# Layer 3 expert blocks: the expert's weights as the stationary operand, gathered per block

### Which function is being tuned?

```python
E, D, F = 8, 128, 512
up   = x @ (wv[e] * sv[e])          # D -> F, sv: one scale per column of F
gate = gelu_tanh(x @ (w[e] * s[e])) # D -> F, s: one scale per column of F
y    = (gate * up) @ (w1[e] * s1[e])# F -> D, s1: one scale per column of D
```

### What was edited?

The block's own expert weights are gathered from DRAM by GpSimd with an indirect DMA, wv, w and the scale column of w in one row per partition (3 buffers of 128 x 1028 float32); only w1 stays in SBUF. In the two first products the weights are stationary and xT moves, 128 columns in four parts each, so that the product comes out turned and its transposes and their copy go. The scale s is applied by the gelu, now in four parts; sv and s1 are both multiplied into w1 during the attention stage.

```diff
     # sort_dve
+        if s["rows"] is not None:
+            tt(s["rows"][:], bidf[:], rk("row8").to_broadcast([P, NBLK]), ALU.add)
     # attention_pool: before, 24 multiplications of wv, w, w1 by their scales
-            for k in scales_at(h, (10, 13, 19)):
-                wt, n, e = SCALES[k]
-                G.wait_ge(sc_load[k % 2], 32 * (k // 2 + 1))
-                G.tensor_tensor(wt[:, e, :], wt[:, e, :], scb[:, k % 2, :], ALU.mult).then_inc(sc_done, 1)
+            if (e := batch_at(h, 10)) is not None:
...
+                G.tensor_tensor(W1[:, e, :], W1[:, e, :], scb[:, e % 2, :], ALU.mult).then_inc(sc_done, 1)
+            if (e := batch_at(h, 19)) is not None:
...
+                G.tensor_tensor(own, own, svc[:, e * HC:(e + 1) * HC].unsqueeze(2).to_broadcast([P, HC, D]), ALU.mult
+                                ).then_inc(sc_done, 1)
     # buffers
-    vyT = [sb(f"vyT{k}", [P, HC, P], c=ph4) for k in range(2)]
+    vw = [sb(f"vw{k}", [P, 2 * T + HC], c=ph4) for k in range(3)]
     # moe3_pe
-                if i >= 4:
-                    PE.wait_ge(y_c, i - 3)
                 PE.transpose(bank[0][:, 0:P], xb[i % 4][:, 0:D], ident[:]).then_inc(xT_m, 1)
...
                 expert[j] = PE.value_load(bid[0:1, j:j + 1], min_val=0, max_val=NE - 1)
                 PE.wait_ge(xT_c, j + 1)
+                PE.wait_ge(vw_load[j % 3], 16 * (j // 3 + 1))
                 if j >= 1:
                     PE.wait_ge(vy_c, j)
-                own = bass.ds(expert[j], 1)
-                mm(bank[2][:], xT[j % 2][:], WB3[:, own, :].rearrange("p a n -> p (a n)")).then_inc(gate_m, 1)
-                mm(bank[1][:], xT[j % 2][:], WA3[:, own, :].rearrange("p a n -> p (a n)")).then_inc(up_m, 1)
+                for at, dst, done in ((T, bank[2], gate_m), (0, bank[1], up_m)):
+                    for f in range(HC):
+                        last = mm(dst[:, f * P:(f + 1) * P], vw[j % 3][:, at + f * P:at + (f + 1) * P], xT[j % 2][:])
+                    last.then_inc(done, 1)
...
-                turned(bank[3], lambda q: vy[j % 2][:, q * P:(q + 1) * P]).then_inc(vyT_m, 1)
...
-                    last = mm(bank[0][:, P:2 * P], vyT[j % 2][:, f, :],
-                              WC3[:, own, f * D:(f + 1) * D].rearrange("p a n -> p (a n)"),
+                    last = mm(bank[3][:, 0:P], vy[j % 2][:, f * P:(f + 1) * P],
+                              W1[:, own, f * D:(f + 1) * D].rearrange("p a n -> p (a n)"),
                               start=(f == 0), stop=(f == HC - 1))
     # moe3_act
-                A.activation(ge[j % 2][:], bank[2][:], ACT.Gelu_apprx_tanh).then_inc(ge_c, 1)
+                for f in range(HC):
+                    own = slice(f * P, (f + 1) * P)
+                    last = A.activation(ge[j % 2][:, own], bank[2][:, own], ACT.Gelu_apprx_tanh,
+                                        scale=vw[j % 3][:, 2 * T + f:2 * T + f + 1])
+                last.then_inc(ge_c, 1)
...
-                A.copy(vyT[j % 2][:].rearrange("p f n -> p (f n)"), bank[3][:]).then_inc(vyT_c, 1)
     # moe3_pool
+        def weights(i):
+            G.indirect_dma_start(vw[i % 3][:], None, vw_all,
+                                 bass.IndirectOffsetOnAxis(ap=vw_rows[:, i:i + 1], axis=0)).then_inc(vw_load[i % 3], 16)
...
         for i in range(NTT):
+            if i == 8:
+                G.wait_ge(*r6.at("bid", 0))
+                for k in range(3):
+                    weights(k)
...
-        for j in range(NBLK):
+        for i in range(3, NBLK + 4):
+            if i < NBLK:
+                G.wait_ge(up_m, i - 2)
+                G.wait_ge(ge_c, i - 2)
+                weights(i)
+            j = i - 4
...
```

More of the change, by code:

```diff
@@ L439, in build @@
     sort0 |= {"ev": r0, "XE": XE0, "logits": (lg0, NQ), "lg_bank": bank[4], "rank_bank": bank[5], "ranks": ranks0,
-              "exp": exp0, "slot": slot0, "bid": bid0, "bidf": bidf0, "gate": gate0}
+              "exp": exp0, "slot": slot0, "bid": bid0, "rows": None, "bidf": bidf0, "gate": gate0}
     GAP, SORT_AT, FIRST = 12, 46, 208
@@ L920, in build @@
     fence(dve2)
-    W3 = [sb(n, [P, NE, T]) for n in ("wv", "w", "w1")]
+    W1 = sb("w1", [P, NE, T])
+    svc = sb("svc", [P, NE * HC])
     XE = sb("XE", [P, NTT, D + 2])
@@ L964, in build @@
     S.dma_start(cosk[:], a["rope_k"].rearrange("p (c n) -> p c n", c=2)).then_inc(*w2_sem.one(16))
+    S.dma_start(svc[:], a["l3_svc"]).then_inc(*w2_sem.one(16))
     va_zero, va_ready, qs_zero = sem("attn_va_zero"), sem("attn_va_ready"), sem("attn_qs_zero")
@@ L1263, in attention_dve @@
                 xf3(b)
-    SCALES = [(wt, n, e) for wt, n in zip(W3, ("l3_sv", "l3_s", "l3_s1")) for e in range(NE)]
     sc_load = [sem(f"scale_load{k}") for k in range(2)]
     sc_done = sem("scale_done")
[L1269 to L1273, removed]
     def attention_pool():
@@ L1282, in attention_pool @@
                 rstd3(b)
-            for k in scales_at(h, (10, 13, 19)):
-                wt, n, e = SCALES[k]
-                G.wait_ge(sc_load[k % 2], 32 * (k // 2 + 1))
-                G.tensor_tensor(wt[:, e, :], wt[:, e, :], scb[:, k % 2, :], ALU.mult).then_inc(sc_done, 1)
+            if (e := batch_at(h, 10)) is not None:
+                if e == 0:
+                    G.wait_ge(*w2_sem.now())
+                G.wait_ge(sc_load[e % 2], 32 * (e // 2 + 1))
+                G.tensor_tensor(W1[:, e, :], W1[:, e, :], scb[:, e % 2, :], ALU.mult).then_inc(sc_done, 1)
+            if (e := batch_at(h, 19)) is not None:
+                G.wait_ge(sc_done, 2 * e + 1)
+                own = W1[:, e, :].rearrange("p (c d) -> p c d", c=HC)
+                G.tensor_tensor(own, own, svc[:, e * HC:(e + 1) * HC].unsqueeze(2).to_broadcast([P, HC, D]), ALU.mult
+                                ).then_inc(sc_done, 1)
             if (b := batch_at(h, -36)) is not None:
@@ L1345, in attention_sp @@
                                     ).then_inc(bd_load, 16)
[L1346 to L1352, removed]
+            if (e := batch_at(h, 5)) is not None:
+                if e >= 2:
+                    S.wait_ge(sc_done, 2 * (e - 2) + 1)
+                S.dma_start(W1[:, e, :], a["l3_w1"][:, e, :]).then_inc(sc_load[e % 2], 16)
+                S.dma_start(scb[:, e % 2, :], a["l3_s1"][e:e + 1].to_broadcast([P, T])).then_inc(sc_load[e % 2], 16)
             if (b := batch_at(h, -15)) is not None:
@@ L1415, in build @@
         eng.wait_ge(x2_done, NB)
-        eng.wait_ge(sc_done, len(SCALES))
+        eng.wait_ge(sc_done, 2 * NE)
     ph4 = ExitStack()
@@ L1438, in build @@
     vy = [sb(f"vy{k}", [P, T], c=ph4) for k in range(2)]
-    vyT = [sb(f"vyT{k}", [P, HC, P], c=ph4) for k in range(2)]
+    vw = [sb(f"vw{k}", [P, 2 * T + HC], c=ph4) for k in range(3)]
+    vw_rows = sb("vw_rows", [P, NBLK], U32, c=ph4)
     yb = [sb(f"yb{k}", [P, D], c=ph4) for k in range(YR)]
@@ L1459, in build @@
     sort3 |= {"ev": r6, "XE": XE, "logits": (lg6, NB), "lg_bank": bank[2], "rank_bank": bank[5], "ranks": ranks6,
-              "exp": exp6, "slot": slot, "bid": bid, "bidf": bidf, "gate": gate}
+              "exp": exp6, "slot": slot, "bid": bid, "rows": vw_rows, "bidf": bidf, "gate": gate}
     selm, ee = sort3["selm"], sort3["ee"]
@@ L1519, in build @@
     XB, YB = 16 * (NBLK // 4), 16 * (NBLK // YR)
-    xT_m, xT_c, gate_m, up_m, vyT_m, vyT_c, y_m, y_c, ge_c, vy_c, di_c, di_x = (
-        sem(f"moe3_{n}") for n in ("xT", "xT_kept", "gate", "up", "vyT", "vyT_kept", "y", "y_kept", "gelu", "vy",
+    vw_load = [sem(f"moe3_weights{k}") for k in range(3)]
+    vw_all = a["l3_vw"].rearrange("p e n -> (p e) n")
+    xT_m, xT_c, gate_m, up_m, y_m, y_c, ge_c, vy_c, di_c, di_x = (
+        sem(f"moe3_{n}") for n in ("xT", "xT_kept", "gate", "up", "y", "y_kept", "gelu", "vy",
                                    "dest", "dest_x"))
@@ L1534, in build @@
         + tuple(f"s{l}" for l in LANES))
-    WA3, WB3, WC3 = W3
     def mixer_pe(g):
@@ L1690, in moe3_pe @@
         expert = {}
-        for i in range(NBLK + 3):
+        for i in range(NBLK + 2):
             if i < NBLK:
@@ L1702, in moe3_pe @@
                 PE.wait_ge(xT_c, j + 1)
+                PE.wait_ge(vw_load[j % 3], 16 * (j // 3 + 1))
                 if j >= 1:
                     PE.wait_ge(vy_c, j)
-                own = bass.ds(expert[j], 1)
-                mm(bank[2][:], xT[j % 2][:], WB3[:, own, :].rearrange("p a n -> p (a n)")).then_inc(gate_m, 1)
-                mm(bank[1][:], xT[j % 2][:], WA3[:, own, :].rearrange("p a n -> p (a n)")).then_inc(up_m, 1)
+                for at, dst, done in ((T, bank[2], gate_m), (0, bank[1], up_m)):
+                    for f in range(HC):
+                        last = mm(dst[:, f * P:(f + 1) * P], vw[j % 3][:, at + f * P:at + (f + 1) * P], xT[j % 2][:])
+                    last.then_inc(done, 1)
             j = i - 2
-            if 0 <= j < NBLK:
+            if j >= 0:
                 PE.wait_ge(vy_c, j + 1)
                 if j >= 1:
```

(26 more changed lines are left out.)

### What does the profiler show before the change?

How to read it: one execution, slowest core, us unless ns; L and a number is a source line. 1 busy time by engine, 2 the same in 40 slices (tenths; PEclk the granted TensorE clock), 3 DMA queues, 4 the chain that set the end, 5 groups by cost and what they waited for, 6 DMA issues and landing times.

```text
span 1587.9 us, 22121 instructions
## 1 busy us (share of the span) xinstructions
PE 1187.9 (75%) x6178; PEld 651.0 (41%) x6178; DVE 922.4 (58%) x2507; ACT 731.0 (46%) x1903; POOL 498.6 (31%) x478
## 2 busy tenths in 40 slices
PE   4201999965945878888888888867679989888970
PEld 3100777752422424424334333353135545545550
DVE  5642777767366688778778776544533343534214
ACT  4442666652310376666666665503223453343434
POOL 1275344414014343333433430217711121111120
PEclk7555999985965699979879886757789999999995
DMA  9411122230004133323332331001110001001005
GB/s 327 152 53 52 53 59 59 56 116 29 24 27 113 21 105 93 62 97 64 96 102 38 110 88 41 8 14 49 51 32 23 26 26 28 26 24 27 21 24 159
DMA packets 74211, 102.14 MB, mean 64 GB/s; under 512 B 15368, under 2 KB 52912, under 8 KB 73648
## 3 DMA queue, kind: packets, MB, share of 16 engines
q1 hardware_dynamic: 63744, 80.14, 18.6%
q0 software_dynamic: 9344, 20.07, 3.8%
q10 hardware_dynamic: 1008, 0.51, 0.1%
HBM read 71.32 MB, written 30.29 MB: 64 GB/s over the span
## 4 chain that ended last, share of the span: by engine, by line
PE 52%; DVE 18%; POOL 10%; issue 9%; ACT 7%; DMA 3%; SPq 1%; POOLq 0%; ACTq 0%; DVEq 0%
PE bank L101 47%; DVE qmax L1207 5%; POOL x_scr L1798 4%; POOL x_scr L659 4%; PE bank L195 3%; DVE hT L634 2%; DVE ub L98 2%; ACT ST L530 2%; POOL y_scr L664 1%; DMA yk<-y_scr 1%; ACT hg L555 1%; DVE X L92 1%; DVE yk L98 1%; PE bank L1698 1%; DVE xn_l L95 1%
## 5 line engine op out<-in xcount | busy, mean ns | idle before, releaser
L1207 DVE TENSOR_REDUCE qmax<-bank 128x1 f32<-128x512 f32 x512 | 329.1, 685 | 114.7 <-PE bank L101 110.0
L1153 ACT ACTIVATE ex<-bank 128x512 f32<-128x512 f32 x512 | 277.6, 594 | 183.8 <-PE bank L101 182.8
L101 PE MATMUL bank<-QS,KS 32*128 32x512 f32 x512 | 143.1, 550 | 63.1 <-DVE qmax L1207 54.7
L98 DVE SCALAR_TENSOR_TENSOR ub<-ST,decay,BXT 128x8 f32<-128x8 f32 x511 | 115.1, 225 | 97.2 <-ACT ST L530 78.7
L1803 POOL DMA_INDIRECT y_scr<-yb,di x72 | 70.2, 974 | 320.7 <-ACT yb L1760 316.0
L101 PE MATMUL bank<-KS,QS 24*128 24x512 f32 x512 | 152.4, 564 | 15.4 <-DVE qmax L1207 9.8
L530 ACT ACTIVATE ST<-ub 128x8 f32<-128x8 f32 x512 | 106.1, 207 | 125.5 <-DVE ub L98 105.7
L101 PE MATMUL bank<-ex,VA 128*32 128x512 f32 x1024 | 161.1, 707 | 0.0
L101 PEld LDWEIGHTS bank<-QS,KS 32*128 32x128 f32 x512 | 55.5, 202 | 209.4 <-ACT ex L1153 200.6
L92 DVE TENSOR_TENSOR vy<-ge,bank 128x512 f32<-128x512 f32 x72 | 49.5, 688 | 141.8 <-PE bank L101 125.5
L664 POOL DMA_INDIRECT y_scr<-yb,di x72 | 68.9, 957 | 112.1 <-ACT yb L561 109.8
(11 more groups left out here) (300 smaller groups left out, 2173.2 us busy)
## 6 DMA issues: line engine op xcount, KB each, us to landing
ST<-gate_d SPq DMA_DIRECT2D x32, 512.0 KB, 5.5
x_scr<-in_fill SPq DMA_DIRECT2D x2, 4680.0 KB, 18.6
xb<-x_scr SPq DMA_DIRECT2D x144, 65.0 KB
yk<-y_scr SPq DMA_DIRECT2D x16, 512.0 KB, 4.0
QS<-qhl SPq DMA_DIRECT2D x96, 64.0 KB
w<-in_l_w SPq DMA_DIRECT2D x16, 256.0 KB, 4.6
scb<-in_l_s SPq DMA_DIRECT2D x16, 256.0 KB, 5.8
y_scr<-yb,di POOLq DMA_INDIRECT x144
```

Source lines behind the costliest of these rows:

```text
L98: return V.scalar_tensor_tensor(out=o, in0=x, scalar=s, in1=y, op0=op0, op1=op1)
L101: return PE.matmul(o, l, r, start=start, stop=stop)
L1153: A.activation(ex[:, n % 8, :], se_bank[n % 3][:], ACT.Exp, scale=SM_SCALE).then_inc(ex_sem, 1)
L1207: V.tensor_reduce(qmax[:, b % 2, r, 4 * g + q:4 * g + q + 1], sc_bank[j % 3][:], AX_X, ALU.max).then_inc(mx_sem, 1)
```

### How fast was the old version?

| what | value |
|---|---|
| time, median of three runs | 1592.85 us (1589.89 to 1595.54) |
| profiled execution, its own time | 1589.15 us |
| its span | 1587.9 us |
| mean granted TensorE clock | 0.829 of full speed |
| busy, whole span | PE 75%, DVE 58%, ACT 46%, POOL 31% |
| chain that ended last | PE 52%, DVE 18%, POOL 10% |
| first block's transpose of the loop | 1159.30 us |
| last wait on y_scr stores before the end stage | 1545.93 us |
| PE busy, 1200 to 1260 us | 56.67 of 60 us, clock 0.97 |
| PE busy, 1440 to 1500 us | 56.97 of 60 us, clock 1.00 |
| DMA, 1200 to 1260 us | 23 GB/s, 9% of the engines |

### Did it help?

Faster: a run takes 3.0% less time than it did.

The changed kernel takes 1539.31 us, the median of four runs (1534.32 to 1541.15), beside 1591.37 us before in the same comparison; the ratio is 0.9696 (95% interval 0.9666 to 0.9726). The time fell by 52 us between the medians and by 50.8 us between the profiled spans, nearly twice the 29 us that were forecast. Ratios and their intervals are estimated from the single executions in the fast state, so they differ a little from the quotient of two medians.

A forecast was written before the change was run, and what follows sets the result against it. TensorE was taken to bound the last expert loop. Terms of -31 + 5 - 4 + 4 = -26 us, and a few more for matmuls no longer addressed by the register, gave 1564 us, range 1545 to 1590.

The forecast's parts named there:

- The narrow products: Last expert loop: eight 128-column products (1.79 us) replace two of 512 columns (1.72 us) per block, 5 us back.
- TensorE's queue runs without a gap: Last expert loop, where recurrent matmuls fill in: TensorE bounds it, each item starting where the last leaves off.
- The register load for the expert stays in PE's queue.: Last expert loop: loading the expert's number remains among TensorE's instructions; the sum has no term for it.
- a few more: Allowance beyond the sum of -26 us, for matmuls whose addresses no longer hang on the register, reaching 1564 us.
- The transposes: Last expert loop: the four transposes of vy go, 0.43 us a block, 31 us over 72 blocks.
- more than 1 us of slack: Last expert loop: the product follows the split gelu later, but has more than 1 us to spare.
- The four gelus of a block: ScalarE, last expert loop: one gelu of 0.60 us becomes four of about 0.27 us each, staying under TensorE's time.
- The three early gathers: GpSimd, among the scatters holding back the first block: three gathers of 1.0 us each, 4 us more.
- the scale multiplications: Attention stage: the multiplications that leave it were off its path; no term in the sum.
- One pipeline step fewer and the wait in the last blocks: Last eight or so blocks: the 0.45 us wait for y's copy goes, and one end step: 4 us less.
- The rival, slow gathers: Last expert loop: 526 KB landing in 14 us makes blocks 6 us, kernel about 1640 us; chance of slower 0.11.

### Why was the prediction right in its direction and wrong in its size?

The forecast was 1564 us, in a range of 1545 to 1590; the kernel took 1539.31 us.

**The main cause.** Two parts of the change carry the gain, and the forecast had only the first. The turning of vy went: with that alone left out of the kernel before, its loop took 346.4 us in place of 375.4, 29.0 us less. And y moved out of the PSUM bank that it shared with xT into one that nothing else uses: with that added, the loop took 314.5 us, 31.9 us less again. The narrow products and the gelu in parts take some 9 us of this back, which leaves the 51.8 us by which the changed kernel's loop is shorter. Put back alone into the changed kernel, the wait for y's copy that comes with the shared bank lengthened the loop by 23.0 us.

**What bounds the loop: right in 27 of 71 blocks.** The forecast said that TensorE's queue runs without a gap, on a stretch where the recurrent part put three 512-column products between blocks. There the block fell by 0.37 us (5.74 to 5.37 us), as the forecast's own terms give. In 44 of 71 blocks before, the first product stood more than 0.3 us behind its transpose, a TensorE step of 0.11 us; the changed kernel has 10 such blocks.

**The step that failed: "The register load for the expert stays in PE's queue."** In the forecast's sum it cost nothing, before or after. It does stay, but its cost does not. Before, TensorE's instruction stream waited ahead of each transpose for ScalarE's copy of the last y, since xT and y shared a bank. The load of the expert's number stood behind that wait, so it could not begin while TensorE worked off the products it already had. The first product then came 1.01 or 1.02 us after the end of the copy in 30 of the 44 blocks, and under 1.2 us in 12 more. The forecast counted that wait only where a transpose itself stood idle, 4 us in the last blocks. For matmuls "whose addresses no longer hang on the register" it allowed "a few more", under 3 us in its sum. The step from transpose to first product (the gap) shrank by 17.2 us in all (32.7 to 15.5 us). That the load is what shows in the gap, and the wait what exposes it, rests on two runs from opposite sides: with the wait put back into the changed kernel the gap was 30.2 us, and with the load moved one block earlier in the kernel before, the wait untouched, it was 9.9 us and the loop 22.6 us shorter. That the products no longer take their address from the register mattered little: with the wait put back they still came 0.91 us after the copy, 0.10 us sooner, and without the turning, with y in its own bank and register addresses kept, the gap was 14.1 us, beside the changed kernel's 15.5.

The Trainium skill, "PSUM — Partial Sum Buffer", section "PSUM bank collisions raise a hardware error", asks for semaphores by bank and quadrant and not by address. By that rule y and xT, in different columns of one bank, have to wait for each other; no run here tried it without the wait. With the wait for y's copy put back, the changed kernel's loop grew by the 23.0 us above.

The Trainium skill, "DMA: Bandwidth & Descriptors", section "Latency and other measured facts", gives a floor of about 600 ns for `tensor_load`, without saying where it loads from. If the load of the expert's number, from SBUF into a register, is of that kind, the 0.91 to 1.02 us here, which hold the end of the wait and the transpose as well, leave room for it; no run timed the load alone.

**The transposes: mechanism and size right, 31 us forecast.** The step from them to the third product summed to 38.3 us before. Their own 0.43 to 0.44 us a block make 31.7 us of it. The other 6.6 us are two blocks in which that step took 3.7 us, as the third product waited for the copy of xT, once more because of the shared bank; the forecast did not have them. One of the two, in the kernel before:

```profile
1400.52 2.05 PE L101 MATMUL bank<-w,vyT 128*128 x8 [3.12 <-ACT xT L1742]
```

ScalarE was busy there with its recurrent work (four operations of 2.56 us together) ahead of the copy. In the changed kernel, behind the same operations, a first product waits 2.12 us for vy, twice as well, and this is part of the 15.5 us of gap that it still has.

**The narrow products: 5 us back forecast, 1.9 us in the comparison of the two kernels, and some 9 us of loop together with the gelu in parts.** Eight 128-column products took 1.79 us a block and two of 512 took 1.72 us, as forecast. The 5 us are right as a difference of such blocks. The sum fell short of them mainly because in 44 blocks before, those with the gap, the first product took 0.96 in place of 0.86 us. Beside the kernel with wide products and a bank of its own for y (loop 314.5 us), the changed kernel's loop is 9.1 us longer, 7.5 us of it in the two products. The gathers are not the reason: with 69 of the 72 left out the loop was 323.4 us beside 323.6. What is left between the two kernels is the narrow products, the gelu in four parts and what follows from them, and these were not tested apart. The forecast gave vy more than 1 us of slack; in the changed kernel TensorE waited nine times for vy, 5.6 us in all, in the kernel before never. The four gelus of a block took 1.14 us together, close to the 1.08 us forecast.

**The three early gathers: 4 us forecast, 4.2 us measured** at the first transpose; without them the scatters took 81.5 us in place of 85.8. That the scale multiplications were off the path is borne out: the first scatter began at 1073.3 us, before at 1073.0 us.

**One pipeline step fewer and the wait in the last blocks: 4 us forecast.** The third product to the next transpose, without recurrent work between, fell by 3.0 us over five blocks (the forecast said "eight or so"), and the time behind the last transpose by 3.1 us.

**The rival, slow gathers, did not come.** It needed 14 us for 526 KB to land. They landed in 4.2 us, beside 3.8 us for 256 KB before.

**The sum.** First transpose 4.2 us later, loop 51.8 us shorter (transposes of vy 31.7, the wait for xT's copy 6.6, gap 17.2; the other way products 1.9 and the rest some 2, part of it because the last of the summed steps lie behind the loop's end), end 3.1 us shorter: the 50.8 us between the spans, but for rounding. The forecast started from 1592.85 us, and beside the changed kernel the kernel before took 1591.37 us; that is 1.5 us of the miss of 25 us. The rest is some 14 us of gap, 7 us of that second wait and 3 us of products, less small terms the other way; the first two are the shared bank.

### What carries over to other kernels?

Two results of different stages in one PSUM bank can cost more than the idle time that the profile puts down to their wait: here it named 2 to 5 us, and the loop lost 23 to 32. The wait stands in the instruction stream, and what stands behind it, here a register load, begins only when it ends. Look for a constant distance between the end of the awaited copy and the next product, and either give the result a bank of its own or move the load ahead of the wait. And price a block in the stretch where the queue is thin as well as in the one where it is full: here one gained 0.98 us and the other 0.37 us. When a change carries several parts, test them singly; leaving out the turning and parting the banks, without gathers or narrow products, took 1529.04 us. That kernel does not compute the layer, so it prices the parts and is no replacement. With the turning kept, y in a bank of its own was not run; loading the expert's number one block earlier was, and took 22.6 us off the loop with the layer complete.

### What did the runs show of the hardware?

- A load of a register on TensorE holds back matmuls behind it that do not use it: with fixed addresses the first product still came 0.52 us behind the transpose, beside 0.62 us with register addresses. That the load fills this gap is worked out from the run with the load moved, where the product came 0.11 us behind the transpose in most blocks, and 0.23 us where the transpose itself had waited.
- A 512-column float32 product took 0.95 to 0.96 us behind a gap and 0.86 us behind other work; eight 128-column ones took 1.86 us and 1.79 us.
- A gelu of 128x128 with its scale read from a column is shown at 368 ns, beside 265 ns for a copy of that size, yet four follow one another in 1.14 us, where one of 512 columns took 0.60 us.
- 72 gathers of 526 KB, which raised the traffic between 1165 and 1475 us from 30 GB/s (with 3 of them) to 139 GB/s, left the loop's length unchanged within 0.2 us.
